# Spreading the projections of an attention head among its score maxima, and splitting its output later

### What does this kernel compute?

```python
# switch layer, run twice (16 heads, D = 64)
q = jnp.einsum('btc,hdc->bhtd', x, Wq)
k = jnp.einsum('btc,hdc->bhtd', x, Wk)
...
v = jnp.einsum('bthe,bted->bhtd', mix_v, proj_v)
scores = jnp.einsum('bhid,bhjd->bhij', q * scale, k)
probs = jax.nn.softmax(scores, axis=-1)
attn = jnp.einsum('bhij,bhjd->bihd', probs, v)
...
# causal layer, run once between them (16 heads, D = 64)
a = jnp.einsum('nhtd,nhsd->nhts', q, k) / math.sqrt(q.shape[3])
a = jnp.where(causal_forbidden[None, None], -jnp.inf, a)
a = jax.nn.softmax(a, axis=3)
y = jnp.einsum('nhts,nhsd->nthd', a, v).reshape(a.shape[0], t, -1)
return y @ w_o
```

### What was edited?

The list of pieces is put in another order, in the same length. In switch layers the four k projections no longer stand ahead of everything: each is followed by the maxima of query tiles 0 to 3 against it. The q projections 1 to 3 stand just ahead of their chunk's maxima. In the causal layer both the k and the q projection of a chunk stand ahead of that chunk's maxima, and the v projections come right after the first q. In switch layers the high half of a chunk's output is split one step later and the low half two steps later.

```diff
--- before.py
+++ after.py
@@ -581,12 +581,18 @@
             ST = len(steps)
             last_of = {c: max(i for i, s in enumerate(steps) if s[0] == c) for c in range(NCH)}
 
-            pieces = [("q", 0, 0)] + [("k", c, 0) for c in range(NCH)] + [("q", c, 0) for c in range(1, NCH)]
+            pieces = [("q", 0, 0)]
             if not switch:
                 pieces += [("v", 0, 0), ("v", 1, 0)]
             NG = NT // 2
             span = [2 * P * (gr + 1) if causal else T for gr in range(NG)]
             for c in range(NCH):
+                if c == 0 and switch:
+                    for kc in range(NCH):
+                        pieces.append(("k", kc, 0))
+                        pieces += [("max", qb, kc) for qb in range(QB)]
+                    continue
+                pieces += [("k", c, 0)] * (not switch) + [("q", c, 0)] * (c > 0)
                 for qb in range(QB * c, QB * (c + 1)):
                     pieces += [("max", qb, kc) for kc in range(-(-span[qb // 2] // QC))]
                 if c >= 1:
@@ -952,9 +958,9 @@
                             for c in range(NCH - 1):
                                 if i == last_of[c] + 1:
                                     copy_out(n, c)
-                                if switch and i == last_of[c] + 2:
+                                if switch and i == last_of[c] + 3:
                                     output_hi(n, c)
-                            if switch and i == 1 and not first(n):
+                            if switch and i == 2 and not first(n):
                                 output_hi(n - 1, NCH - 1)
                             if i + AHEAD - 1 < ST:
                                 exps(n, i + AHEAD - 1)
@@ -1126,9 +1132,9 @@
                             for c in range(NCH - 1):
                                 if i == last_of[c] + 1:
                                     normalise(n, c)
-                                if switch and i == last_of[c] + 3:
+                                if switch and i == last_of[c] + 5:
                                     output_lo(n, c)
-                            if switch and i == 2 and not first(n):
+                            if switch and i == 4 and not first(n):
                                 output_lo(n - 1, NCH - 1)
                             if not last:
                                 for p in at_step[i]:
```

### What does the profiler show before the change?

How to read it: one execution, slowest core, us unless ns; L and a number is a source line. 1 busy time by engine, 2 the same in 40 slices (tenths; PEclk the granted TensorE clock), 3 DMA queues, 4 the chain that set the end, 5 groups by cost and what they waited for, 6 DMA issues and landing times. The chain is left out here.

```text
span 4889.1 us, 98619 instructions
## 1 busy us (share of the span) xinstructions
PE 4091.9 (84%) x34827; PEld 2612.4 (53%) x34827; DVE 3655.4 (75%) x5130; ACT 3426.4 (70%) x5614; POOL 69.3 (1%) x47
## 2 busy tenths in 40 slices
PE   4489888898898978888889984698988988889877
PEld 2245555555555655555555562455555555555655
DVE  6678887887887857777777747687887887888555
ACT  4378878887887747777777744577887887887322
POOL 0000000000000000000000000000000000000011
PEclk8689999999999989999999987799999999999988
DMA  3612111111111110000000005311111111111200
GB/s 91 147 34 24 19 17 21 17 17 18 22 16 17 20 25 1 2 1 2 2 2 2 1 35 128 79 18 22 18 17 17 23 17 17 21 18 17 57 1 9
DMA packets 460418, 125.90 MB, mean 26 GB/s; under 512 B 414064, under 2 KB 450032, under 8 KB 459904
## 3 DMA queue, kind: packets, MB, share of 16 engines
q1 hardware_dynamic: 459904, 118.95, 14.1%
HBM read 64.39 MB, written 54.53 MB: 24 GB/s over the span
## 5 line engine op out<-in xcount | busy, mean ns | idle before, releaser
L1043 DVE TENSOR_TENSOR prob<-prob 128x1024 f16<-128x1024 f32 (+2 forms) x1472 | 1740.4, 1216 | 314.7 <-ACT prob L895 284.1
L879 ACT ACTIVATE fold<-psum 128x512 f16<-128x512 f32 (+1 forms) x2688 | 1491.5, 593 | 71.2 <-PE psum L754 23.3
L797 PE MATMUL psum<-vpack,prob 128*128 128x129 f16 x10368 | 1440.9, 222 | 48.1 <-DVE prob L1043 25.0
L799 PE MATMUL psum<-vpack,prob 128*128 128x129 f16 x10368 | 1435.4, 221 | 0.0
L895 ACT ACTIVATE prob<-psum 128x1024 f32<-128x1024 f32 x1216 | 1234.7, 1021 | 45.4 <-PE psum L774 42.9
L750 PE MATMUL psum<-qkv 128*128 128x512 f16 (+1 forms) x2688 | 1020.6, 381 | 227.2 <-ACT fold L879 171.1
L797 PEld LDWEIGHTS psum<-vpack,prob 128*128 128x128 bf16 x10368 | 1015.9, 98 | 308.6 <-ACT o_sb L907 74.6
L799 PEld LDWEIGHTS psum<-vpack,prob 128*128 128x128 f16 x10368 | 1021.2, 98 | 263.3 <-issue 48.1
L773 PE MATMUL psum<-qkv 128*128 128x512 f16 (+3 forms) x2688 | 1016.1, 378 | 66.4 <-ACT prob L895 47.9
L774 PE MATMUL psum<-qkv 65*128 65x512 f16 (+3 forms) x2688 | 1017.5, 379 | 0.0
L1011 DVE TENSOR_TENSOR fold<-fold 128x2048 f16<-128x2048 f16 (+3 forms) x1040 | 765.8, 736 | 97.0 <-ACT fold L879 71.4
(11 more groups left out here) (188 smaller groups left out, 2690.8 us busy)
## 6 DMA issues: line engine op xcount, KB each, us to landing
pv_dram<-arena SPq DMA_DIRECT2D x32, 512.0 KB, 4.0
v_dram<-arena SPq DMA_DIRECT2D x16, 1024.0 KB, 6.5
vpack<-v_dram SPq DMA_DIRECT2D x32, 512.0 KB, 7.1
o_dram<-o_now SPq DMA_DIRECT2D x128, 128.0 KB, 1.9
arena<-o_dram SPq DMA_DIRECT2D x128, 128.0 KB
mix_dram<-shared SPq DMA_DIRECT2D x8, 256.0 KB, 2.3
shared<-mix_dram SPq DMA_DIRECT2D x128, 16.0 KB, 2.8
qkv<-in_L_ffn_TW SPq DMA_DIRECT2D x8, 256.0 KB, 3.8
```

What stands on the lines that cost most here:

```text
L797: pe.matmul(o_ps[:, b, 0:2 * D + 1], p_hi(i)[:, cols], v, start=kt == 0 and b % 2 == 0, stop=False, skip_group_check=True)
L799: mm = pe.matmul(o_ps[:, b, 0:2 * D + 1], p_lo(i)[:, cols], v, start=False, stop=end, skip_group_check=True)
L879: act.activation(fold[:, gr % 2, i % 2, kc * QC:kc * QC + w], bank[:, 0:w], ACT.Copy, scale=1.0 / MAX_UNIT).then_inc(sem["work_copied"], 1)
L1043: ins = dve.tensor_tensor(p_lo(i)[:, lo:up], prob[:, i % PB, lo:up], p_hi(i)[:, lo:up], ALU.subtract)
```

### How long did it take before?

| | before |
|---|---|
| time, median of 3 (lowest to highest) | 4912.83 us (4895.82 to 4923.28) |
| time of the profiled execution | 4890.86 us |
| its span | 4889.1 us |
| mean granted clock of TensorE | 0.943 |
| TensorE matmul busy | 4091.9 us (84%) |
| VectorE busy | 3655.4 us (75%) |
| ScalarE busy | 3426.4 us (70%) |

### Did it help?

New time over old: 1.0395, so slower.

| | before | after |
|---|---|---|
| time, median | 4904.32 us (4876.18 to 4923.28, 4 runs) | 5093.86 us (5092.37 to 5102.33, 4 runs) |
| ratio to before | | 1.0395, 95% interval 1.034 to 1.045 |
| span of the profiled execution | 4889.1 us | 5090.6 us |
| mean granted clock of TensorE | 0.943 | 0.927 |
| TensorE busy | 4091.9 us | 4147.1 us |

The kernel became 4% slower with the same instructions. Of the 201.5 us more in the span, TensorE was busy for 55.2 us, the same work at a lower granted clock, and idle for the other 146.3 us. VectorE and ScalarE did the same work as before.

The account below looks back on a forecast made before the run. TensorE was taken to decide in the switch layers. Per head, 2.6 us from projection waits plus 2.3 from fold waits, less 2.8 for new dependences, net 2.1; times 32 heads, 67 us. Forecast 4850 us, between 4785 and 4905.

Parts of the forecast that it names:

- half a step's value products cover about 1 us of it: Switch heads, seven projections with a dependent max product behind: copy and subtraction 1.3 to 1.9 us, 0.4 us left, 2.8 us a head.
- For the causal layer I count nothing.: Causal layer: the same trade made with shorter steps, so no gain or loss was counted.
- The bunched fold ladders as the way to the other side: VectorE gets two ladders at once, query projection 1 waits; with new dependences 2 us more in 48 heads, about 4940 us.
- The wait before the projections as the cost of queuing them together: Switch heads: 15.5 us of TensorE waits before eight projections queued together should nearly vanish, 2.6 us a head gained.
- The late split as worth half of the fold waits: Later output split takes ScalarE's 1.7 us wait away; half the fold waits given back, 12.7 us in 5.5 heads, 2.3 a head.

### Why was the prediction wrong?

The forecast was 4850 us, faster by 1.3%; the kernel took 5093.86 us, slower by 4.0%. The main cause is the new order of the pieces: alone it made the kernel 9.3% slower (5355.5 us), while the late split alone (a chunk's output split one and two steps later) made it 4.6% faster (4676.2 us). With the order, TensorE waits at the max product (the score product whose maxima are taken) that stands right behind the projection it reads, until ScalarE has copied the projection and VectorE has subtracted. These waits are 394.6 us in the change and 18.6 us with the late split alone, 376 us more. That is more than the 319 us by which TensorE's idle time differs between the two traces (the rest of their 405 us in span is 86 us of busy time), because other waits became shorter. The test by a run: with each projection moved three places earlier in the same list, the waits fell to 136.8 us and the kernel took 4862.67 us, 231 us less than the change and 186 us above the late split alone.

In the trace of before, the eight value products of half a step run from 1110.63 us to the start of the projection behind them at 1111.08 us:

```profile
1110.63 0.22 PE L797 MATMUL psum<-vpack,prob 128*128 128x129 f16 x1
...
1111.08 1.08 PE L739 MATMUL psum<-xn_t,w_now 128*128 128x512 f32 x2
```

- **"... half a step's value products cover about 1 us of it; as an estimate 0.4 us stays each time."** This is the step that failed. The wait was 1.37 us each (394.6 us in 288 waits, seven in a switch head and four in a causal one), 1.75 us for a q and 0.99 us for a k: 9.1 us in a steady switch head, where 2.8 us were counted. The chain of copy and subtraction was read rightly as 1.3 to 1.9 us: where VectorE was free, the reader came 1.4 us after a k projection and 1.9 us after a q projection. The cover was not 1 us. What stood between projection and reader took 0.49 us in the mean, and half a step's value products (eight of them) take 0.45 us, as the rows above show. The estimate of 0.4 us also lies near the short end of the chain, while three of the seven projections are q with the long one. VectorE's order adds to this, but little: about 0.15 us a wait in the mean, nearly all of it at the third q of a switch head, where it was in a fold ladder for 1.26 us after the copies and TensorE waited 2.39 us.
- **"For the causal layer I count nothing."** Wrong. It lost 4.4 us a head, some 66 us of the 190. With the projections three pieces earlier its heads were back at 64.7 us from 68.6, and the readers behind its projections waited as those of the switch layers did, so it is the same wait.
- **The bunched fold ladders as the way to the other side.** The first two pairs of query tiles end their maxima together, so that VectorE gets two ladders of folds at once. Together with the new dependences this was priced at 2 us more a head, 4940 us in all. The dependences alone were 6.3 us more than counted in a steady switch head. The ladders are not seen to cost in the change by the way that was named: query projection 1 was subtracted as soon as it was copied in 30 of 32 switch heads, and was behind the ladders only in the first head of each of the two layers, by 1.6 us. They cost in another kernel: with the k projections ahead and the q projections three pieces early, taking the maxima tile by tile again gave 100.6 us. There the way is full fold buffers, ScalarE's late output copy and a stop of the value products of up to 2.4 us.
- **The wait before the projections as the cost of queuing them together.** Right that it would vanish (93.8 us to none that shows), only in part right about why it was there. With the projections still queued together and only the split late it fell to 37.4 us. The 2.62 us by which a projection started late in the trace of before came behind a wait of 2.95 us of ScalarE for the normalised output, which the prediction saw but did not take out of this term. Its 500 us hold 5.3 heads of 94.3 us, not six or 5.5, which makes the term 2.9 us a head in place of 2.6.
- **The late split as worth half of the fold waits, 2.3 us a switch head.** Right in kind, far too small: 7.1 us a head (94.3 to 87.2) with the old order. The waits behind fold copies fell from 171.1 to 33.9 us, four fifths and not half, and the wait before the projections fell with them. ScalarE's own wait of 215.8 us went to 13.0, and the time fell by 222 us.
- **The clock.** Not in the sum. The granted clock fell from 0.943 to 0.927 in the mean, and TensorE's busy time for the same products rose by 55.2 us.

The Trainium skill, "Perfetto Trace Analysis", Optimization Strategy, says that where the most-contended engine changes over time, performance may be improved by interleaving the regimes. Here it did not: the clustered projections cost TensorE 37.4 us of waiting once the split was late, and spreading the four k projections, even three pieces ahead of their readers, gained nothing (13.5 us slower).

The whole in one line, each step a kernel that ran: late split and old order 4676.2 us; the causal order and the q projections next to their chunk, three pieces early, +72.4; maxima by key chunk, +100.6; k projections spread, +13.5; all projections but the first q and the first k of a head moved from three pieces early to directly ahead of their readers, +231.2; that is the change, 5093.86 us. These prices hold in this order of steps: the kernel of the first one (4748.59 us) still has 117.2 us of waiting for subtractions, and the waits that the second one brings (ScalarE for the reduction, TensorE for the output copy) are not in the change.

### What carries over to other kernels?

Where a producer's result passes through two other engines before its reader, spreading the producers among their readers can cost more than the cluster did. Here one independent piece between them gave back 209 us and three gave back 231 us. To price such a move, take the whole chain from the producer's end to its reader, and read from the timeline what stands between them and how long it takes: an assumed 1 us was 0.45 us here. Look also at what the last engine of the chain does just before. A change that mixes two moves should be run as two kernels: here the moving of a split by one and two steps was worth 4.6%, and the reordering hid it. A part seen to cost in one kernel need not cost in another: the bunched ladders showed their waits only once the projections were moved. A wait in the queue of an engine that frees banks and buffers for the others can be worth its full length, as ScalarE's was here, with that engine busy for only 70% of the span.

### What did the runs show of the hardware?

The weight of a single in-order wait was not expected: a ScalarE wait of 1.7 us, 128 times, went with 222 us in 4898. Behind a stretch in which TensorE was busy for 1.61 of 4 us the granted clock was 0.50 in the next 2 us and 0.74 in the 2 us after that; over the whole run the same products kept TensorE busy for 55.2 us longer than before. With the new order and the early split together the mean clock was 0.916 and TensorE's busy time 4215.9 us, for the same matrix products that took 4061.2 us with the late split and the old order.
